# New slot tables for four engines in a two-layer cross-attention kernel, with the third one-hot on VectorE

**Trace summary.** One profiled execution on the slowest core, in us unless ns is written; L12 is line 12 of the kernel. 1 busy time (PEld: TensorE's weight loads), 2 busy tenths in 40 slices (PEclk: granted clock), 3 DMA queues, 4 the chain that ended last, 5 costly groups with the idle time before them and its releaser, 6 DMA issues.

```text
span 252.6 us, 8173 instructions
## 1 busy us (share of the span) xinstructions
PE 205.0 (81%) x3172; PEld 163.3 (65%) x3172; DVE 196.7 (78%) x334; ACT 178.6 (71%) x386; POOL 185.3 (73%) x263
## 2 busy tenths in 40 slices
PE   3713978379969997999799979997979789999673
PEld 1112757247747886688667867786769667889562
DVE  7689665636656997889879897889778977787982
ACT  3442778958896898769876987698848878586501
POOL 6997257144958776999499949996797479687672
PEclk9975699959968999999999999999999999999999
DMA  5499646424643554237423742354001010301002
GB/s 189 126 256 240 168 121 189 135 63 112 176 111 87 161 150 131 63 88 209 125 71 89 194 131 83 106 130 117 16 25 43 14 57 5 108 4 43 3 0 83
DMA packets 32740, 26.66 MB, mean 106 GB/s; under 512 B 3146, under 2 KB 30522, under 8 KB 32702
## 3 DMA queue, kind: packets, MB, share of 16 engines
q1 hardware_dynamic: 31110, 24.82, 35.2%
q10 hardware_dynamic: 1592, 1.32, 2.3%
HBM read 11.09 MB, written 2.12 MB: 52 GB/s over the span
## 4 chain that ended last, share of the span: by engine, by line
POOL 36%; issue 16%; PE 16%; DVE 14%; ACT 7%; SPq 5%; DMA 4%; ACTq 1%; POOLq 0%; DVEq 0%
DVE negm L1285 5%; POOL kv L546 4%; POOL kvf L542 3%; SPq L320 3%; POOL o L593 3%; POOL xb L553 2%; POOL onehot L611 2%; DVE prod L1323 2%; POOL tg L537 2%; POOL x L606 2%; POOL crs L521 2%; POOL tg L603 2%; DMA xres<-in_x_dram 2%; DMA kst<-k 2%; ACT probs L1100 2%
## 5 line engine op out<-in xcount | busy, mean ns | idle before, releaser
L1285 DVE TENSOR_REDUCE negm<-ps_a 128x8 f32<-128x1024 f32 x60 | 73.1, 1218 | 23.2 <-PE ps_a L683 23.2
L1100 ACT ACTIVATE probs<-ps_b 128x1024 f32<-128x1024 f32 x64 | 65.0, 1016 | 11.5 <-PE ps_b L661 11.0
L683 PE MATMUL ps_a<-kst,qst 62*128 62x128 bf16 x480 | 25.1, 226 | 8.6 <-DMA kst<-k 6.6
L661 PE MATMUL ps_b<-qst,kst 64*128 64x128 bf16 x512 | 26.2, 223 | 7.1 <-ACT probs L1100 6.9
L661 PEld LDWEIGHTS ps_b<-qst,kst 64*128 64x128 bf16 x512 | 15.0, 96 | 16.0 <-issue 6.6
L683 PEld LDWEIGHTS ps_a<-kst,qst 62*128 62x128 bf16 x480 | 17.1, 99 | 10.7 <-issue 7.4
L833 PE MATMUL ps_l<-kv,onehot 128*128 128x128 bf16 x288 | 21.4, 219 | 2.6 <-DVE vpad L1312 2.1
L833 PEld LDWEIGHTS ps_l<-kv,onehot 128*128 128x128 bf16 x288 | 17.7, 98 | 4.9 <-DVE vpad L1312 2.4
L546 POOL TENSOR_TENSOR kv<-kvf,kv 128x512 bf16<-128x512 f32 x16 | 18.3, 1159 | 2.0 <-ACT kv L1091 2.0
L542 POOL TENSOR_TENSOR kvf<-kvf,kv 128x512 f32<-128x512 f32 x16 | 18.5, 1158 | 1.6 <-ACT kvf L1086 1.6
L593 POOL TENSOR_TENSOR o<-prod 128x256 f32<-128x256 f32 x14 | 10.3, 739 | 11.5 <-DVE prod L1323 11.5
(11 more groups left out here) (200 smaller groups left out, 578.6 us busy)
## 6 DMA issues: line engine op xcount, KB each, us to landing
qst<-q SPq DMA_DIRECT2D x48, 128.0 KB, 2.4
kst<-k SPq DMA_DIRECT2D x38, 128.0 KB
xT<-in_xT_dram SPq DMA_DIRECT2D x8, 256.0 KB, 3.3
cT<-in_ctxT_dram SPq DMA_DIRECT2D x8, 256.0 KB, 2.9
cg<-in_ctx_dram SPq DMA_DIRECT2D x8, 256.0 KB, 4.4
xres<-in_x_dram SPq DMA_DIRECT2D x8, 256.0 KB, 4.4
out_dram<-outg SPq DMA_DIRECT2D x7, 256.0 KB, 2.6
kst<-k ACTq DMA_DIRECT2D x10, 128.0 KB
```

What stands on the lines that cost most here:

```text
L661: last = nc.tensor.matmul(ps_b[:, 512 * e + (t % 4) * P:512 * e + (t % 4 + 1) * P], kst[p][rows, t, at:at + S], qst[p][rows, t, at:at + S] ...
L683: last = nc.tensor.matmul(bank[:, 512 * e + (t % 4) * P:512 * e + (t % 4 + 1) * P], qst[p][rows, t, at:at + S], kst[p][rows, t, at:at + S] ...
L1100: act.activation(probs[b % 3][:, 1024 * c:1024 * (c + 1)], ps_b[:, :], ACT.Exp, scale=SCALE).then_inc(exp_ok, 1)
L1285: nc.vector.tensor_reduce(negm[j % 2][:, b % 2, :, 4 * c:4 * c + 4], max_bank(i)[:, :].rearrange("p (e t k) -> p e t k", e=2, t=4), AX.X, ...
```

**Starting point.**

| | before |
|---|---|
| median of three runs | 253.24 us |
| the profiled execution: its time / its span | 254.36 us / 252.6 us |
| mean granted TensorE clock | 0.945 |
| PE busy | 205.0 us (81%) |
| DVE busy | 196.7 us (78%) |
| ACT busy | 178.6 us (71%) |
| POOL busy | 185.3 us (73%) |
| 144.80 to 171.10 us, one steady group period: PE, DVE, ACT, POOL busy | 23.86, 22.77, 21.31, 22.17 us |

**Computes.**

```python
# layer 0
qh, kh, vh = heads(q @ Wq.T + bq), heads(k @ Wk.T + bk), heads(v @ Wv.T + bv)
attn = einsum('bhqd,bhkd->bhqk', qh, kh) / sqrt(dk)
attn = where(mask == 0, -1e9, attn)
out = einsum('bhqk,bhkd->bhqd', softmax(attn), vh) @ Wo.T + bo
x = layer_norm(out + q) * ln_gamma + ln_beta
# layer 1
q = split(rmsnorm(x, gamma_q) @ Wq.T)
kn = rmsnorm(ctx, gamma_kv); k = split(kn @ Wk.T); v = split(kn @ Wv.T)
w = square(relu(einsum('bhqd,bhkd->bhqk', q, k) / sqrt(hd)))
w = where(abs(arange(K) - idx[:, :, None]) <= 1, w, 0)
out = einsum('bhqk,bhkd->bhqd', w / maximum(w.sum(-1), 1e-6), v)
return x + out @ Wo.T
```

**Modification.** Only the order of instructions on four engines and the engine of one operation change; SyncE and the list that drains the pipeline stay. The diff cut to its core (for PE, ACT, POOL and DVE the slot table is written anew as one branch for each `u`; what moves is shown):

```diff
 # GpSimd
-                if u == 7 and is_group(G - 1) and G - 1 < K:
-                    ... squares of x1
-                    third_onehot(g)
+                elif u == 1:
+                    residual_kv(G, 1)
+                    scale_kv(G + 1)
+                elif u == 2:
+                    residual_k(G + 2)
+                    low_kv(G, 0)
+                    low_q(G + 2)            # was first in u == 1
...
+                elif u == 7:
+                    sum_v(2 * (G - 2) + 1)
+                    max_terms(2 * G + 3)    # was ahead of sum_v
+                    squares(G - 1)
 # TensorE
+                if u == 0: ...
+                    if n == FIRST:
+                        project_q(0, -1)
+                        first_masks(0)      # was ahead of project_q
+                elif u == 1:
+                    project_k(G + 2)
+                    project_wo1(G - 3)
+                    to_tokens(2 * (G - 1) + 1)   # was ahead of project_wo1
+                    select_k(GROUP * (G - 2))
+                elif u == 2:
+                    scores_kq(n)
+                    select_k(GROUP * (G - 2) + 1)   # was the last of u == 1
+                    scores_qk(n + 2 * LEAD)
+                    project_v(G + 1, G)
+                    turn_on(G - 1)
+                    select_k(GROUP * (G - 2) + 2)
+                    select_k(GROUP * (G - 2) + 3)
 # ScalarE
+                elif u == 1:
+                    exps(n)
+                    middle_q(G + 2)
+                elif u == 2:
+                    middle_kv(G, 0)         # was the last of u == 1
+                    high_k(G + 2)           # was behind exps
+                    exps(n)
+                    copy_v(G + 1)
+                    copy_onT(G - 1)
+                    middle_kv(G, 1)
+                elif u == 3:
+                    exps(n)
+                    copy_kv(G + 1, 0, (0,))
+                    middle_k(G + 2)         # was ahead of copy_kv
+                    copy_kv(G + 1, 0, (1,))
+                elif u == 4:
+                    exps(n)
+                    copy_kv(G + 1, 1, (0,))
+                    copy_pv(2 * G)
+                    copy_max_rows(2 * G + 2)
+                    copy_kv(G + 1, 1, (1,))  # was ahead of copy_pv
 # VectorE
+                elif u == 1:
+                    maxima(n + 2 * LEAD)
+                    keys(G + 2)
+                    result(G - 3)
+                    normalise(2 * (G - 1) + 1)   # was ahead of result
+                    product_k(GROUP * (G - 2))
+                    product_k(GROUP * (G - 2) + 1)
+                elif u == 3:
+                    maxima(n + 2 * LEAD)
+                    scores1(G - 2)
+                    layer0(G - 1)
+                    square_scores1(G - 2)   # was ahead of layer0
...
+                elif u == 6: ...
+                    product_v(GROUP * (G - 2) + 1)
+                    onehots(G - 1, 0)       # was in u == 7
+                elif u == 7: ...
+                    product_v(GROUP * (G - 2) + 3)
+                    onehots(G - 1, 1)
+                    onehots(G - 1, 2)       # was on GpSimd
```

More of the change, by code:

```diff
@@ new lines, in low_q, with residual_k, low_k @@
+            def low_q(g):
+                pool.wait_ge(q_mid, g + 1)
+                pool.tensor_tensor(q3[:, 2, :], rq[:, :], q3[:, 1, :], ALU.subtract).then_inc(q_lo, 1)
+            def residual_k(g):
+                pool.wait_ge(k_hi, g + 1)
+                pool.tensor_tensor(kf[:, :], kf[:, :], k3[:, 0, :], ALU.subtract).then_inc(k_r, 1)
+            def low_k(g):
+                pool.wait_ge(k_mid, g + 1)
+                pool.tensor_tensor(k3[:, 2, :], kf[:, :], k3[:, 1, :], ALU.subtract).then_inc(k_lo, 1)
@@ new lines, in max_terms, with scale_kv @@
+            def max_terms(j):
+                i = j % 2
+                pool.wait_ge(a_max, 4 * (j + 1))
+                need(pool, mT_ps, j - 1)
+                pool.tensor_copy(mcat[i][:, :, :, 0, :], negm[i][:, :, :, :]).then_inc(m_hi, 1)
+                pool.wait_ge(m_hi, j + 1)
+                pool.tensor_tensor(mcat[i][:, :, :, 1, :], negm[i][:, :, :, :], mcat[i][:, :, :, 0, :], ALU.subtract).then_inc(m_lo, 1)
+            def scale_kv(g):
+                pool.wait_ge(cssq_ok, g + 1)
+                need(pool, crs_ok, g)
+                pool.tensor_tensor(cms[:, :], cssq[g % 2][:, :], rms_eps[:, :], ALU.add).then_inc(cms_ok, 1)
+                pool.wait_ge(cms_ok, g + 1)
+                need(pool, kvf_ok, 2 * (g - 1))
+                pool.tensor_tensor(crs[g % 2][:, :], cms[:, :], m_half[:, :], ALU.pow).then_inc(crs_ok, 1)
@@ L540, in residual_kv, with squares @@
+            def squares(g):
+                pool.wait_ge(x1_ok, g + 1)
+                pool.tensor_tensor(tg[:, :, :], x1[g % 2][:, :, :], x1[g % 2][:, :, :], ALU.mult).then_inc(sqx_ok, 1)
             def residual_kv(g, half):
@@ L606, in affine, with step @@
                 pool.tensor_tensor(x1[g % 2][:, some, :], tg[:, some, :], rows_bc[:, 2:3, :].to_broadcast([P, size(w), P]), ALU.add).then_inc(x1_ok, 1)
[L608 to L611, removed]
+            def step(n):
+                G, u = n // 8, n % 8
+                if u == 0:
+                    if is_group(G):
+                        residual_kv(G, 0)
+                    if is_group(G - 1):
+                        residual_input(G - 1)
+                elif u == 1:
+                    if G >= 1 and is_group(G):
+                        residual_kv(G, 1)
+                    if 0 <= G < NG - 1:
+                        scale_kv(G + 1)
+                elif u == 2:
+                    if 0 <= G < NG - 2:
+                        residual_k(G + 2)
+                    if is_group(G):
+                        low_kv(G, 0)
+                    if 0 <= G < NG - 2:
+                        low_q(G + 2)
+                elif u == 3:
+                    if n == 3:
+                        residual_kv(0, 1)
+                    if G >= 1 and is_group(G):
+                        low_kv(G, 1)
+                    if 0 <= 2 * G + 2 < NP:
+                        max_terms(2 * G + 2)
+                elif u == 4:
+                    if n == -4:
+                        scale_kv(0)
+                    if 0 <= G < NG - 2:
+                        low_k(G + 2)
+                    if is_group(G - 2):
+                        least(G - 2)
+                        denominator(G - 2)
+                    if is_group(G - 1):
+                        scales(G - 1)
+                elif u == 5:
+                    if n == 5:
+                        low_kv(0, 1)
+                    if is_group(G - 2):
+                        weights(G - 2)
+                elif u == 6:
+                    if is_group(G - 2):
+                        sum_v(2 * (G - 2))
+                    if is_group(G - 1):
+                        affine(G - 1)
+                elif u == 7:
+                    if is_group(G - 2):
+                        sum_v(2 * (G - 2) + 1)
+                    if 0 <= 2 * G + 3 < NP:
+                        max_terms(2 * G + 3)
+                    if is_group(G - 1) and G - 1 < K:
+                        squares(G - 1)
@@ L866, in select_v, with turn_o1_early, project_c0, first_masks @@
                 select(b, 1).then_inc(selv_ps, 1)
+            def turn_o1_early(g):
+                pe.wait_ge(on_ok, 2 * g + 5)
+                turn_o1(g)
+            def project_c0():
+                pe.wait_ge(bv_ok, 1)
+                nc.tensor.matmul(ps_tok[:, 0:P], bv_rep[:, :], woT, start=True, stop=True).then_inc(c0_ps, 1)
+            def first_masks(g):
+                if g == 0:
+                    pe.wait_ge(ones_ok, 1)
+                pe.wait_ge(rows01_ok, g + 1)
+                keep_columns(g, (ps_s, ps_l)[g])
@@ L908, in step @@
                         select_k(GROUP * (G - 2) + 3)
-                if u == 3:
-                    if is_group(G + 1) and G >= 0:
+                elif u == 3:
+                    scores_kq(n)
+                    scores_qk(n + 2 * LEAD)
+                    if 0 <= G < NG - 1:
                         project_kv(G + 1, 0)
@@ L930, in step @@
                         select_v(GROUP * (G - 2) + 2)
+                    if n == FIRST + 6:
+                        project_q(1, -1)
+                    if is_group(G - 2):
                         select_v(GROUP * (G - 2) + 3)
-                if u == 7:
+                    if n == -2:
+                        project_v(0, -1)
+                elif u == 7:
+                    scores_kq(n)
+                    if n == FIRST + 7:
+                        project_k(1)
+                    scores_qk(n + 2 * LEAD)
                     if is_group(G - 1):
                         project_q1(G - 1)
[L935 to L942, removed]
+                    if n == -1:
+                        project_kv(0, 0)
             for n in range(FIRST, END):
@@ L1074, in copy_v, with copy_kv @@
```

(233 more changed lines are left out.)

277 lines of the change are left out of this document (54 added, 223 removed).

**Estimate beforehand.** A loop between TensorE, VectorE and GpSimd, none full, was taken to bound the 26.2 us period. 0.8 us a period over five, 4.0 us, less 0.5 us for the masks, gave 249.7 us (246.3 to 253.4, 8 in 10).

**After the run.** Run time stayed within half a per cent, down by 0.46%.

The changed kernel takes 253.3 us (median of 20 runs, 251.91 to 254.38); the kernel before, measured in 20 runs beside it, 254.62 us. The ratio is 0.9954, with a 95% interval of 0.9937 to 0.9972: 1.2 us faster, where 3.5 us were forecast. The ratio is worked out from the fast runs alone, so it is not quite the quotient of the two medians.

The account below looks back on a forecast made before the run.

Parts of the forecast that it names:

- A loop between the engines: Steady group period of 26.2 us: no engine is full; VectorE's and GpSimd's work, with VectorE waiting for GpSimd's squares, bounds it.
- The third one-hot was slack on GpSimd: Steady periods, behind the squares: its 1.57 us lie outside the loop and are mostly slack, GpSimd already waiting 1.4 us each.
- VectorE "pays nothing": Slots 6 and 7: the third one-hot's 0.6 us costs nothing, as one moves ahead of a maximum that waits 1.37 us.
- The order around the key products: VectorE's wait there, 1.1 us a period, mostly goes by reordering; 0.7 us counted, as TensorE has only 2.4 us to spare.
- The second selection ahead of the scores: Key products: one of three reorderings, with the earlier result and key copies, that together were to gain 0.7 us a period.
- Layer 0's sum ahead of the squared scores: VectorE, before the moments: they come up to 0.3 us sooner, of which 0.1 us a period was counted.
- 0.8 us a period: Whole gain counted per group period: 0.7 us at the key products and 0.1 us from layer 0's earlier sum.
- Five equal periods: The gain of 0.8 us a period was counted over five periods, 4.0 us in all, with the drain unchanged.
- The masks cost 0.5 us: Pipeline fill: 0.5 us taken off the gain for the mask matmul and copy, now behind the first query projection.
- The late query term: Pipeline fill: the low query term, three GpSimd operations later, might hold the DMA issue queue, 3 us in each of two periods.
- the slower way: Late query term holds the DMA queue and the loop shortens by only 0.2 us: 258 us; slower by over 1%, chance 0.09.

**Why the forecast gain shrank to a third.**

The main cause: the change holds a gain of 1.6%, about 4 us, and gives more than half of it back in two places. With the first mask matmul put back ahead of the first query projection the kernel took 252.1 us, with ScalarE's key-value copies whole again 252.07 us, with both 251.02 us, 1.6% under the kernel before (ratio 0.9844, interval 0.9821 to 0.9866); the change as it stands takes 253.3 us (0.9954).

- **A loop between the engines sets the period, not one engine, and it closes over GpSimd's squares: right for the kernel before only.** There VectorE waits for the squares, works without a gap up to the layer 1 result, and TensorE waits 0.42 us for that result. In the changed kernel VectorE, released by the squares, then stands 0.67 us for TensorE, so the squares are no longer what is late. The loop that sets the period there is TensorE's 14.4 us without a gap, the moments, the layer norm and the layer 1 queries.
- **The third one-hot was slack on GpSimd: right about GpSimd.** With the one-hots' part of the change alone (the third one on VectorE, the first one a slot earlier), GpSimd's wait for the moments grew from 1.14 to 2.20 us and the kernel got no faster, though GpSimd leads the chain of waits before with 36%. The forecast's 1.4 us for that wait was a mean over three steady waits of 1.14 us and one of 2.20 us outside. With the third one-hot put back on GpSimd, the changed kernel measured 0.9987 of the kernel before (0.995 to 1.0024), which decides nothing.
- **VectorE "pays nothing": wrong.** The one-hot fits into idle time as forecast. But moved alone, into the kernel before, it made it 0.43% slower (ratio 1.0043, interval 1.0026 to 1.0059) and the period 26.54 us instead of 26.26 us. GpSimd, now earlier, was already at its low key term (1.16 us) when VectorE's square of the scores began, and the square took 0.60 us instead of 0.36 us, inside the loop. In the whole change it takes 0.45 us.
- **The order around the key products, 0.7 of 1.1 us a period: the step that failed.** The forecast took VectorE's wait there as time that the loop gives back, limited by the 2.4 us that TensorE is idle in a period. The wait did fall by 0.44 us (1.11 to 0.67 us), but the period by 0.25 us. And with the copies whole the wait is 0.67 us again at a period of 25.8 us. TensorE's idle time lies elsewhere: these products are fed from its stretch of 14.4 us without a gap, which begins to set the period as soon as its own 0.42 us wait for the result is out. That swap alone, result ahead of normalisation and the output projection ahead of the transposition, took the kernel before to 252.8 us (0.9936) and its period from 26.26 to 25.92 us, more than the whole change. The second selection ahead of the scores, counted as a gain, goes with 0.18 us more of TensorE's time in that stretch (1.86 us against 1.68 us); no run undoes it alone.
- **Layer 0's sum ahead of the squared scores, 0.1 us a period: wrong.** The sum does start earlier, but the squared scores stand between it and the moments instead of ahead of it, and the moments wait for both all the same. From the start of the sum of the key products, which gives the scores, to GpSimd's use of the moments it took 5.14 us before and 5.13 us after.
- **The split of ScalarE's copies: not counted at all.** Its second half holds a bank of PSUM, the memory into which TensorE writes, that TensorE needs for the value selection. TensorE waited 0.40 us there, and the maximum behind it slipped. Whole copies brought the period from 26.01 to 25.8 us. So "0.8 us a period" was in truth 0.3 us from the swap, partly given back, 0.25 us net.
- **Five equal periods: wrong.** In the profiled executions the three steady periods gave 0.72 us together, the one before them lost 0.37 us, and the last one, up to the moments, gave 1.06 us. That the total still came to 1.2 us, with a quarter of a microsecond a steady period and the masks' loss beside it, is owed in good part to this last period, which the forecast did not look at. So it is chance that the kernel with both parts undone comes close to the 3.5 us forecast: its steady period of 25.77 us is 0.49 us shorter than before, not 0.8 us.
- **The masks cost 0.5 us: undersized.** The matmul and the copy behind the first projection delay the first keys by 0.9 us, and undoing them is worth 1.2 us by the medians (the two intervals just overlap, 0.9868 to 0.9945 and 0.9937 to 0.9972), or 1.05 us with the copies whole in both kernels. How a delay in the first 10 us reaches the end is not shown: in both pairs it has shrunk to 0.15 us or less by the first exponential. That route stays open.
- **The late query term does not hold the queue of DMA issues long enough to matter: the slower way did not come.** In the profiled execution the exponentials of slots 0 to 11 start 0.3 to 1.1 us later than before, those of slots 12 to 20 as early as before or up to 0.6 us earlier. No run moves that term alone.

**What to carry to other kernels.**

Spare time of an engine counts only where the loop passes through it: follow the loop engine by engine and look for stretches without a gap. A wait that one engine has for another is not what the period gains when it goes: here 0.44 us less of waiting came with 0.25 us less of period, as a second loop stood close behind the first. In a rewritten slot table every moved line is a term of the sum, also those that look like tidying: a copy cut in two held its PSUM bank longer, and a matmul taken out of the first loads' shadow delayed the first keys by more than its own 0.6 us. Time freed on GpSimd can cost, as it moves GpSimd's instructions ahead of VectorE's: the order in which the two start decides which one is held up.

**What the hardware showed unexpectedly.**

A one-hot on VectorE (128x512, bfloat16) took 0.34 us at 151.17 us, where it started 0.17 us ahead of a GpSimd instruction; two in a row took 1.68 us at 154.69 us, each started while a GpSimd instruction was running. The second of the two (155.56 us, 0.81 us long) ended 0.15 us after the GpSimd instruction that was running at its start (155.44 to 156.22 us). The Trainium skill, page "SBUF — State Buffer", section "Who interferes with whom", says that VectorE's `tensor_scalar` can enter a mode that uses the port pair shared with GpSimd, and that the one that issues first keeps the other out. The trace agrees: 0.34 us where VectorE was first, over 0.8 us each where GpSimd was.

The square of the scores (128x192, float32) behaved alike: 0.36 us where it started 0.07 us ahead of a GpSimd instruction of 1.16 us, and 0.45, 0.60 and 1.10 us where that instruction had 0.23, 0.39 and 0.89 us left when the square began.

The attention values of one pair of sequences (64 matmuls) took 3.41 us in the changed kernel and 2.06 us in the one with the masks put back, at the same place in the fill, as the granted clock returned from 1.2 to 2.4 GHz at another moment. Between 52 and 59 us the mean granted clock was 0.56 of full speed in the one and 0.76 in the other. With the masks put back and the copies whole as well it was 0.56 again, and these matmuls took 3.64 us, so the moment does not follow the masks.
